# Three weight loads issued by GpSimd's queue instead of SyncE's

## The diff under test

The three loads leave the end of SyncE's prologue. GpSimd's queue issues the encoder weights ahead of its rotation of projection 3 (the second chunk of the keys of the first sequence), and the output and base weights behind it. The transfers themselves, their destinations and their semaphores are the same.

```diff
@@ SyncE's prologue
             sp.dma_start(ks[STACK:STACK + MROWS, :, :, :].rearrange("p b h s -> p (b h) s"),
                          one[:, :].unsqueeze(1).to_broadcast([MROWS, B * H, S])).then_inc(one_in, 16)
             stack(sp, POOL_ROPE[0], ROWS, stack_in)
-            load_raw(sp, 3, encT)
-            load_raw(sp, 1, woT)
-            load_raw(sp, 2, W_base)
@@ GpSimd's prologue
             for k in range(2):
                 pool.wait_ge(trig_in[k], 16)
             pool.wait_ge(trig_st, 2)
+            load_raw(pool, 3, encT)
             rotate(POOL_ROPE[0])
+            load_raw(pool, 1, woT)
+            load_raw(pool, 2, W_base)
             low_x(1)
             for m in POOL_ROPE[1:3]:
                 rotate(m)
```

## The program it belongs to

```python
q = rope((x @ w_q.T).reshape(b, s, H, HD))        # k the same way, v without rope
k = rope((x @ w_k.T).reshape(b, s, H, HD))
v = (x @ w_v.T).reshape(b, s, H, HD)
att = softmax(einsum('bqhd,bkhd->bhqk', q, k) / sqrt(HD))
x = layernorm(x + einsum('bhqk,bkhd->bqhd', att, v).reshape(b, s, E) @ w_o.T)

base = x @ W_base + b_base
h = relu(einsum('btd,ndh->nbth', x, W_enc) + b_enc)
recon = einsum('nbth,nhd->nbtd', h, W_dec) + b_dec
adp = connected_idx[argmin(mean((recon - x) ** 2, axis=(2, 3)), axis=0)]
mid = relu(einsum('btd,bdr->btr', x, W_down[adp]) + b_down[adp])
out = layernorm(x + base + einsum('btr,brd->btd', mid, W_up[adp]) + b_up[adp])
```

## Baseline

| | before |
|---|---|
| median of 3 runs (lowest to highest) | 216.9 us (216.08 to 218.08) |
| time of the profiled execution | 216.81 us |
| its span, slowest core (all cores) | 215.0 us (212.7 to 215.0) |
| TensorE busy, share of the span | 191.2 us, 89% |
| VectorE, ScalarE, GpSimd busy | 141.7, 122.3, 63.5 us |
| TensorE busy in 30-35, 35-40, 40-45, 45-50 us | 2.98, 3.19, 4.59, 5.00 us |
| granted clock in the same stretches | 0.89, 0.50, 0.59, 1.00 |
| DMA share, 15-20, 20-25, 25-30, 30-35, 35-40 us | 0.62, 0.44, 0.64, 0.53, 0.61 |

### One profiled run, no edit

The page is one execution under the profiler, slowest core; times in us unless marked ns, Lnnn a source line. Parts: engine busy times, 40 slices in busy tenths (PEclk is TensorE's granted clock), DMA queues, the critical chain, the costliest instruction groups (busy, mean ns, idle before and its releaser), DMA issues.

```text
span 215.0 us, 4240 instructions; the slowest of 8 cores (212.7 to 215.0 us)
## 1 busy us (share of the span) xinstructions
PE 191.2 (89%) x1564; PEld 130.0 (60%) x1564; DVE 141.7 (66%) x325; ACT 122.3 (57%) x263; POOL 63.5 (30%) x77
## 2 busy tenths in 40 slices
PE   7769877797998899998999999999998999999990
PEld 2447563484544444554768564487847756999870
DVE  3586965758669669789755988964773450356355
ACT  4336271669789979658474476566537679104010
POOL 2074877464787873640000001000000110011003
PEclk9979996589999999999999999999999999999996
DMA  6835545530050371167500000000000010000102
GB/s 165 186 116 168 107 114 185 164 95 6 5 146 0 98 183 65 34 194 180 93 4 0 2 5 0 0 5 2 0 5 0 3 48 3 0 0 12 41 0 98
DMA packets 16216, 13.60 MB, mean 63 GB/s; under 512 B 3666, under 2 KB 14867, under 8 KB 16131
## 3 DMA queue, kind: packets, MB, share of 16 engines
q1 hardware_dynamic: 16004, 12.88, 22.7%
q0 software_dynamic: 192, 0.46, 0.7%
HBM read 5.86 MB, written 1.05 MB: 32 GB/s over the span
## 4 chain that ended last, share of the span: by engine, by line
PE 53%; DVE 14%; ACT 11%; issue 7%; SPq 7%; DMA 5%; POOL 1%; DVEq 0%; ACTq 0%
PE work L1092 21%; PE ps_o L1092 12%; PE ps_s L1092 10%; PE ps_m L1092 8%; DVE mx L833 5%; ACT pr L596 5%; SPq L385 4%; DMA trig<-sinT 3%; ACT turning L589 3%; DMA x<-encT 2%; SPq L410 2%; DVE x L910 1%; DVE xraw L961 1%; ACT parts L589 1%; ACT yT L589 1%
## 5 line engine op out<-in xcount | busy, mean ns | idle before, releaser
L833 DVE TENSOR_REDUCE mx<-ps_m 128x1 f32<-128x512 f32 x128 | 84.8, 685 | 32.9 <-PE ps_m L1092 31.5
L596 ACT ACTIVATE pr<-ps_s 128x512 f32<-128x512 f32 x128 | 74.6, 600 | 40.2 <-PE ps_s L1092 39.3
L1092 PE MATMUL ps_m<-ks,qs 96*128 96x512 bf16 x128 | 50.8, 399 | 3.9 <-DVE mx L833 3.8
L1092 PE MATMUL ps_s<-qs,ks 98*128 98x256 bf16 x256 | 49.4, 276 | 4.1 <-ACT pr L596 3.8
L533 POOL TENSOR_TENSOR rstd<-ve,mhalf 128x1 f32<-128x1 f32 x16 | 8.5, 548 | 110.4 <-DVE ve L905 110.4
L1092 PEld LDWEIGHTS ps_s<-qs,ks 98*128 98x128 bf16 x256 | 17.9, 98 | 23.6 <-ACT pr L596 11.5
L1092 PE MATMUL ps_o<-pr,vs 128*17 128x256 f32 x512 | 30.7, 380 | 0.0
L1092 PE MATMUL work<-xt,wqkv 128*128 128x512 f32 (+1 forms) x60 | 22.0, 455 | 3.2 <-POOL wqkv L496 3.2
L1092 PEld LDWEIGHTS ps_o<-pr,vs 128*17 128x17 f32 x512 | 13.4, 97 | 14.0 <-issue 4.4
L1092 PEld LDWEIGHTS ps_m<-ks,qs 96*128 96x128 bf16 x128 | 12.7, 99 | 13.5 <-DVE mx L833 9.9
L589 ACT ACTIVATE parts<-turning 128x512 bf16<-128x512 f32 (+1 forms) x20 | 10.9, 546 | 14.0 <-POOL turning L524 6.5
(11 more groups left out here) (133 smaller groups left out, 245.3 us busy)
## 6 DMA issues: line engine op xcount, KB each, us to landing
ks<-parts SPq DMA_DIRECT2D x22, 128.0 KB, 2.4
qs<-parts SPq DMA_DIRECT2D x12, 128.0 KB, 2.4
qs<-parts SPq DMA_DIRECT2D x21, 64.0 KB, 2.0
xraw<-xT SPq DMA_DIRECT2D x4, 256.0 KB, 4.3
x<-x SPq DMA_DIRECT2D x1, 1024.0 KB, 7.5
out<-x SPq DMA_DIRECT2D x4, 256.0 KB, 2.2
turning<-wup SPq DMA_DIRECT2D x1, 520.0 KB
x<-decT SPq DMA_DIRECT2D x1, 512.0 KB, 6.5
```

The source lines that it names most:

```text
L596: nc.scalar.activation(pr[:, i % PR_RING, k % 2, 2 * (k // 2):2 * (k // 2) + 2, :], ps_s[:, k % 2, :, :], ACT.Exp, scale=float(HD) ** -0.5 ...
L833: nc.vector.tensor_reduce(mx[:, h // HC, k % 2, h % HC:h % HC + 1], ps_m[:, k % 2, :], AX_X, ALU.max).then_inc(mx_st, 1)
L1092: return nc.tensor.matmul(dst, lhsT, rhs, start=first, stop=last, skip_group_check=True)
```

## Measured

Run time went up by 1.3%.

The changed kernel takes 220.17 us (median of 4 runs, 220.08 to 220.72), the kernel before 216.68 us (4 runs, 216.08 to 218.08): ratio 1.0134 with a 95% interval of 1.0093 to 1.0175. It is slower, by 1.34%. Which core is the slowest differs between executions, so the mean span of the eight cores is given beside it; where it is taken over several executions, those are the ones in which neither die shows the slower state.

The account below looks back on a forecast made before the run. The prediction took TensorE to be held up by others where the change acts. Removing 0.73 us of its idle time, 0.5 us net after later waits, gave 216.4 us, range 214.7 to 218.3 us.

Parts of the forecast that it names:

- strongest counter-case: Encoder's 512 KB share DMA engines with stacks and second input; input 2 us later gives 218.2 us; slower by over 1%: 0.13.
- a gain of 0.73 us: At bank `gram`: ScalarE's 2.83 us encoder wait goes altogether, saving the 0.73 us of it that is TensorE idle time.
- A wait for the input that was mostly work: Second sequence's input: its lateness already holds TensorE for 1.57 us through ScalarE's copies.
- 0.5 us net: Whole kernel: of the 0.73 us saved, later waits may swallow some, leaving 0.5 us.
- GpSimd's issue cost: GpSimd's two other issues: 0.53 us each against 0.87 us idle; GpSimd falls behind 0.2 us, 0.5 if issues cost more.
- The two loads behind the rotation: Output and base weights on GpSimd: ScalarE's split of projection 4 moves 0.2 to 0.5 us, clear of TensorE by over 1 us.
- The clock: Stretch where the change acts: the low clock may end a little sooner; no size given.

## Looking back

### Why the prediction was wrong

- **The main cause.** The change puts a weight load ahead of the copies that TensorE waits for. The encoder's 512 KB are issued at the same moment as the last row of the key stack of projection 1 (the 128 KB copies that bring the rotated keys into the tile `ks`), from another queue; that row lands 6.0 to 7.7 us after its issue on the eight cores, where it took 3.1 to 3.3 us before, and TensorE stands idle for 2.28 to 4.32 us ahead of its first row maxima on all eight cores, where before none waited. With the encoder load alone moved, the kernel was 0.79% slower (0.42 to 1.16%) with waits of 2.24 to 3.47 us, and the mean span of the eight cores rose by 1.9 us; with that load issued 1.34 us later relative to the row, on the same queue, the wait was gone on all eight cores and the mean span was level with the kernel before; with it issued right behind the row on SyncE's queue and nothing else moved, the wait was gone too and the mean span was 0.5 us under the kernel before.

- **The step that failed: where the contention was looked for.** The prediction's strongest counter-case was that the encoder shares the DMA engines "with the stacks and the second sequence's input", but it priced only a late input, at 218.2 us with a small chance, and gave the stacks no term. The input wasn't what came late: none of the cores shows ScalarE waiting for it after the change. What was missing was the last key row. Before, on the slowest core, it is issued at 18.47 us and lands 3.1 us later, at about 21.6 us, and the first row maxima (`ps_m`) start at 22.06 us. Of that 0.5 us, some 0.25 us pass between landing and start in the changed kernel too, so the row had about 0.2 us of slack. The sum should have held a term "last key row later by up to 4 us", and it would have stood against a gain of 0.73 us.

- **A wait for the input that was mostly work.** The prediction said that the input's lateness already holds TensorE for 1.57 us through ScalarE's copies. On that core ScalarE itself waits for the input for only 0.34 and 0.17 us; the rest is its own copying and rounding.

- **The gain was there, its row only in part.** The prediction said that ScalarE's wait for the encoder goes altogether and that TensorE saves the 0.73 us of idle time, 0.5 us net. After the change no core's ScalarE waits for the encoder. With the encoder load alone brought forward, on SyncE's queue behind the row, the kernel took 216.38 against 217.21 us, ratio 0.9976 (0.9952 to 1.0000), and the mean span of the eight cores fell from 213.97 to 213.45 us: about the 0.5 us forecast. That the size fits is partly luck: the idle time from which it was read stands on two of the eight cores only (0.73 and 0.23 us), and which waits made up the rest isn't shown.

- **What the full change pays back.** On the slowest core TensorE is 3.89 us late at the first `ps_m` (25.95 against 22.06) and 2.70 us at the first exponential (47.46 against 44.76). A part of this comes from waits that a late TensorE no longer meets: for ScalarE's copies (0.71 to 1.68 us on the eight cores before, none after) and for the PSUM bank `gram`, which ScalarE empties.

- **GpSimd's issue cost.** It was taken as 0.53 us, perhaps more, each; it is 0.72 to 0.77 us for a weight load. The forecast that this doesn't reach TensorE held: the chain of waits of the changed kernel doesn't pass through these issues.

- **The two loads behind the rotation.** The output and base weights were forecast as harmless. Alone they made the kernel 0.71% slower (0.37 to 1.05%) and raised the mean span of the eight cores by 1.7 us: the last key row of projection 3, on its way for 5.44 us instead of 2.5 us, held TensorE by 1.24 to 3.25 us at step u=16. In the full change no core has that wait in the profile, since TensorE already comes 3 us later; the stack is there in time. So the first wait is the one that the full change pays.

- **The clock.** The prediction hoped that the low clock would end sooner. Behind the 4.32 us without work the granted clock was 0.50 in 25 to 30 us, the lower of the two levels (1.2 of 2.4 GHz), where it was 1.00 before, and again 0.50 and 0.65 in 40 to 50 us against 0.59 and 1.00. Between the first exponential and the second `turn_maxima` (the second transpose of the row maxima) the lateness grows from 2.70 to 3.24 us (55.23 against 51.99), and the span ends 3.3 us later. So the low clock moved and didn't end sooner on this core. It isn't the loss, though: the granted clock of the whole span, averaged over the eight cores, is 0.962 before and 0.963 after.

- **Open.** The full change (1.0134) stands above the encoder alone (1.0079), though the profiles of both show only the first wait; the intervals overlap (1.0093 to 1.0175 and 1.0042 to 1.0116). In the profiled executions the eight cores' mean span is the same, 216.0 us in both, against 213.9 us before, so the profiles give no sign of a further cost. Open too is what the second queue adds to being ahead of the row: no run issued the encoder load ahead of it on SyncE's own queue. The three loads went out as 816 packets on SyncE's queue and as 304 larger ones on GpSimd's (the packet counts of the two queues before and after), and whether that matters wasn't tried.

The Trainium skill, in "DMA: Bandwidth & Descriptors", section "Issuing engines are not separate DMA queues", says that transfers started by different engines run on the same 16 DMA engines and interleave, and that a second issuer saves only the time to initiate them. The trace agrees: a row issued by SyncE was late by 4.6 us (7.7 against 3.1) when GpSimd issued 512 KB just ahead of it. A high share of the DMA engines alone doesn't do that: in 20 to 25 us it rose from 0.44 to 0.95 here, but also to 0.85 with the same load right behind the row on SyncE's queue, where the row took 3.0 to 3.4 us.

### What to carry to other kernels

A queue is also an order. Right behind the urgent copies in the same queue, the bulk load left them at 3.0 to 3.4 us in both runs that tried it. Moved to another engine's queue it is issued as soon as that engine is free, and the small copy that the next stage waited for, issued 0.1 us later, paid with about twice its time. Before moving a load, find what is in flight at its new issue time and which of it has no slack; then bring the load forward behind that copy, in the same queue, as the run that was 0.24% faster did.

### What the runs showed of the hardware

- A 128 KB copy from tile to tile on the core took 3.1 to 3.3 us from issue to landing on the eight cores, 6.0 to 7.7 us when 512 KB from another queue were issued 0.1 us ahead of it, and 3.1 to 3.4 us when they were issued 1.34 us later than that. No offset in between was measured.
- For the last key row of projection 3, on the slowest core of each run: 2.5 us with none of the three loads ahead of it, 5.44 us with 512 KB, 7.66 us with 1 MB.
- The issue of a weight load holds GpSimd for 0.72 to 0.77 us, that of a row of the stack mostly for 0.53 us; on SyncE's queue the same loads showed 0.47 to 0.62 us.
